# Graph layer with edge sums: the found rows of a superblock are turned after the first look-up of the next one, in four parts

## What was changed

`turn_ranks(t)` stands in the loop now, after the first look-up of superblock t+1, and the first `sum_p` of the step stands behind it. The 16 transposes are cut into four parts of four. Each part fills one bank of `found[1]`; parts 2 and 3 use the banks of parts 0 and 1 again, so each waits until the split of the part before it in that bank is done. `found[0]` is left to the look-up. ScalarE rounds and VectorE splits in four parts of 500 elements; VectorE does so after the mask and the first two hot columns of superblock t+1. The turning of the last superblock stands behind the loop.

```diff
-        HALF_F = H // 2
+        TURNED = 4
+        PART_F = H // TURNED
+        def turned_ranks(i):
+            return found[1][:, i % 2 * BANK:(i % 2 + 1) * BANK].rearrange("p (f l) -> p f l", l=P)[:, :, 0:C]
...
                 def round_ranks(u):
-                    for i in range(2):
-                        act.wait_ge(ranks_turned, ps * (2 * SORTED) + u * 2 + i + 1)
-                        nc.scalar.copy(by_rank[:, 0, i * HALF_F:(i + 1) * HALF_F, :],
-                                       found[i][:].rearrange("p (f l) -> p f l", l=P)[:, :, 0:C]).then_inc(rank_top, 1)
+                    for i in range(TURNED):
+                        act.wait_ge(ranks_turned, ps * (TURNED * SORTED) + u * TURNED + i + 1)
+                        nc.scalar.copy(by_rank[:, 0, i * PART_F:(i + 1) * PART_F, :], turned_ranks(i)).then_inc(rank_top, 1)
...
-                round_ranks(0)
                 with act.Fori(0, SORTED - 1) as t:
+                    round_ranks(t)
                     for step in range(STEPS):
...
-                    round_ranks(t + 1)
+                round_ranks(SORTED - 1)
...
                 def split_ranks(u):
-                    for i in range(2):
+                    for i in range(TURNED):
...
-                split_ranks(0)
                 with dve.Fori(0, SORTED - 1) as t:
...
+                    dve.wait_ge(chosen, ps * (SORTED * ALL_WIDTHS) + t * ALL_WIDTHS + ALL_WIDTHS)
                     mark(u)
                     for step in range(STEPS):
                         if step:
                             choose(u, step - 1)
                         make_hot(u, step)
+                        if step == 0:
+                            split_ranks(t)
...
-                    split_ranks(u)
+                split_ranks(SORTED - 1)
...
-                def turn_ranks(u):
-                    for i in range(2):
-                        pe.wait_ge(chosen, ps * (SORTED * ALL_WIDTHS) + u * ALL_WIDTHS + ALL_WIDTHS)
-                        for f in range(HALF_F):
-                            last = nc.tensor.transpose(found[i][:, f * P:f * P + C], found_h[:, :, i * HALF_F + f], ident[0:C, 0:C])
+                def turn_ranks(u, chosen_all):
+                    pe.wait_ge(chosen, chosen_all)
+                    for i in range(TURNED):
+                        if i >= 2:
+                            pe.wait_ge(rank_in, ps * (TURNED * SORTED) + u * TURNED + i - 1)
+                        for f in range(PART_F):
+                            last = nc.tensor.transpose(found[1][:, i % 2 * BANK + f * P:i % 2 * BANK + f * P + C],
+                                                       found_h[:, :, i * PART_F + f], ident[0:C, 0:C])
                         last.then_inc(ranks_turned, 1)
...
-                turn_ranks(0)
                 with pe.Fori(0, SORTED - 1) as t:
                     for step in range(STEPS):
-                        if step < 2:
-                            pe.wait_ge(rank_in, ps * (2 * SORTED) + t * 2 + step + 1)
                         look_up(t + 1, step)
                         if step == 0:
-                            pe.wait_ge(rank_in, ps * (2 * SORTED) + t * 2 + 2)
+                            turn_ranks(t, ps * (SORTED * ALL_WIDTHS) + t * ALL_WIDTHS + ALL_WIDTHS)
+                            sum_p((t + 1) * STEPS, t * 2 + 2, 0)
+                            pe.wait_ge(rank_in, ps * (TURNED * SORTED) + t * TURNED + TURNED)
                         for g in groups_unsorted(step):
                             unsort(t, g)
-                        bank_free(added_t, step, False)
-                        sum_p((t + 1) * STEPS + step, t * 2 + 2 + step // RP, step)
+                        if step:
+                            bank_free(added_t, step, False)
+                            sum_p((t + 1) * STEPS + step, t * 2 + 2 + step // RP, step)
...
-                    turn_ranks(t + 1)
+                turn_ranks(SORTED - 1, ps * (SORTED * ALL_WIDTHS) + SORTED * ALL_WIDTHS)
```

More of the change, by code:

```diff
@@ L423, in _ @@
                             sums_s(t, g)
-                sp.wait_ge(ranks_turned, ps * (2 * SORTED) + 2 * SORTED)
+                sp.wait_ge(ranks_turned, ps * (TURNED * SORTED) + TURNED * SORTED)
                 for dram, place in by_blocks(x, x_blocks, 0, QB):
@@ L778, in split_ranks @@
                 def split_ranks(u):
-                    for i in range(2):
[L781 to L786, removed]
+                    for i in range(TURNED):
+                        dve.wait_ge(ranks_turned, ps * (TURNED * SORTED) + u * TURNED + i + 1)
+                        dve.wait_ge(rank_top, ps * (TURNED * SORTED) + u * TURNED + i + 1)
+                        fs = slice(i * PART_F, (i + 1) * PART_F)
+                        nc.vector.tensor_tensor(by_rank[:, 1, fs, :], turned_ranks(i), by_rank[:, 0, fs, :], ALU.subtract).then_inc(rank_in, 1)
                 dve.wait_ge(top_done, ps + 1)
@@ L1034, in _ @@
                     for step in range(STEPS):
-                        if step < 2:
-                            pe.wait_ge(rank_in, ps * (2 * SORTED) + t * 2 + step + 1)
                         look_up(t + 1, step)
                         if step == 0:
-                            pe.wait_ge(rank_in, ps * (2 * SORTED) + t * 2 + 2)
+                            turn_ranks(t, ps * (SORTED * ALL_WIDTHS) + t * ALL_WIDTHS + ALL_WIDTHS)
+                            sum_p((t + 1) * STEPS, t * 2 + 2, 0)
+                            pe.wait_ge(rank_in, ps * (TURNED * SORTED) + t * TURNED + TURNED)
                         for g in groups_unsorted(step):
                             unsort(t, g)
-                        bank_free(added_t, step, False)
-                        sum_p((t + 1) * STEPS + step, t * 2 + 2 + step // RP, step)
+                        if step:
+                            bank_free(added_t, step, False)
+                            sum_p((t + 1) * STEPS + step, t * 2 + 2 + step // RP, step)
                         for g in SUMS[step]:
                             sum_s(t, g)
-                    turn_ranks(t + 1)
-                pe.wait_ge(rank_in, ps * (2 * SORTED) + 2 * SORTED)
+                turn_ranks(SORTED - 1, ps * (SORTED * ALL_WIDTHS) + SORTED * ALL_WIDTHS)
+                pe.wait_ge(rank_in, ps * (TURNED * SORTED) + TURNED * SORTED)
                 for step in range(STEPS):
```

## What the kernel has to compute

```python
h = jnp.maximum(_layernorm(x, axis=-1), 0.0)          # x: 12500 x 16
h = h @ W_node.T
rf = edge_attr_64 @ W_review.T                        # 400000 edges x 64
m = (h[src] + rf) * edge_weight1
out = x + jax.ops.segment_sum(m, dst, num_segments=12500)
```

## Baseline

| | |
|---|---|
| time, median of 3 runs | 2005.44 us (2003.98 to 2007.25) |
| profiled execution: its own time, span | 2002.07 us, 2000.3 us |
| PE busy | 1602.5 us (80%) |
| DVE busy | 1566.0 us (78%) |
| POOL busy | 1391.7 us (70%) |
| ACT busy | 895.5 us (45%) |
| chain that ended last | DVE 39%, issue 21%, PE 19%, DVEq 15%, ACT 4% |
| mean granted TensorE clock | 0.88 |

### Profiler output for the unedited kernel

One profiled execution on the slowest core, in us unless ns is written; L12 is line 12 of the kernel. 1 busy time (PEld: TensorE's weight loads), 2 busy tenths in 40 slices (PEclk: granted clock), 3 DMA queues, 4 the chain that ended last, 5 costly groups with the idle time before them and its releaser, 6 DMA issues.

```text
span 2000.3 us, 75085 instructions
## 1 busy us (share of the span) xinstructions
PE 1602.5 (80%) x23874; PEld 1565.7 (78%) x23874; DVE 1566.0 (78%) x3975; ACT 895.5 (45%) x3561; POOL 1391.7 (70%) x1301
## 2 busy tenths in 40 slices
PE   0117798887979988798988989898887988989776
PEld 0117798887979888798987889888787988989764
DVE  5987788887878878787887878888787887878844
ACT  1202254444445544444544545444444544444452
POOL 3625777777777777777677767767776776767720
PEclk9658899998989989898998989899898998989855
DMA  3503344453443544445344444544444544444622
GB/s 116 92 12 98 83 99 105 94 115 86 111 104 88 116 90 104 100 92 122 85 107 100 92 105 99 115 93 93 107 99 92 112 102 100 97 98 110 107 49 43
DMA packets 512172, 191.43 MB, mean 96 GB/s; under 512 B 472234, under 2 KB 495359, under 8 KB 511479
## 3 DMA queue, kind: packets, MB, share of 16 engines
q1 hardware_dynamic: 469361, 173.64, 37.5%
q0 software_dynamic: 40000, 10.32, 4.6%
q10 hardware_dynamic: 2368, 2.02, 0.4%
HBM read 182.96 MB, written 2.89 MB: 93 GB/s over the span
## 4 chain that ended last, share of the span: by engine, by line
DVE 39%; issue 21%; PE 19%; DVEq 15%; ACT 4%; DMA 2%; ACTq 0%; SPq 0%
DVE big L742 16%; PE found L979 8%; PE seg L1014 5%; DVE mid L746 4%; DVEq L763 4%; DVEq L771 4%; DVE perm L757 3%; DVE hit_p L746 2%; DVE big L702 2%; PE found L987 2%; DVE big L737 2%; ACT mid L545 2%; DMA big<-in_dst_dram 2%; PE seg L1005 2%; DVE acc L767 2%
## 5 line engine op out<-in xcount | busy, mean ns | idle before, releaser
L487 POOL DMA_INDIRECT vals_p<-h_ext,idx_t x1250 | 1376.7, 1101 | 521.5 <-issue 364.7
L979 PE MATMUL found<-table,big 128*128 128x128 f16 (+4 forms) x15360 | 864.6, 221 | 83.9 <-DVE big L702 28.9
L979 PEld LDWEIGHTS found<-table,big 128*128 128x128 f16 x15360 | 840.5, 104 | 96.5 <-issue 95.4
L545 ACT ACTIVATE sel_p<-hit_p,wgt_t 128x64 f32<-128x64 f16 x1250 | 325.6, 335 | 891.6 <-DVE hit_p L746 891.6
L742 DVE COPY_PREDICATED big<-mask,found 125x128 f32<-125x128 uint8 x1440 | 434.7, 302 | 217.8 <-DVE big L742 13.7
L1014 PE MATMUL seg<-mid 128*96 128x64 f32 x3750 | 401.7, 267 | 115.7 <-ACT mid L558 115.5
L1014 PEld LDWEIGHTS seg<-mid 128*96 128x96 f32 x3750 | 378.1, 182 | 128.4 <-ACT mid L545 77.6
L545 ACT ACTIVATE mid<-mid,wgt_t 128x64 f32<-128x64 f16 x1875 | 468.1, 332 | 14.5 <-DVE mid L746 14.5
L702 DVE TENSOR_SCALAR big<-low_all,own 128x2004 f16<-128x2004 f16 x484 | 337.9, 741 | 11.5 <-DMA low_all<-low_dram 11.5
L1005 PE MATMUL seg<-sel_p,vals_p 128*80 128x64 f32 x2500 | 236.0, 244 | 0.0
L1005 PEld LDWEIGHTS seg<-sel_p,vals_p 128*80 128x80 f32 x2500 | 214.7, 161 | 0.1
(11 more groups left out here) (128 smaller groups left out, 315.3 us busy)
## 6 DMA issues: line engine op xcount, KB each, us to landing
low_all<-low_dram SPq DMA_DIRECT2D x120, 501.0 KB
mid<-in_edge_attr_dram SPq DMA_DIRECT2D x375, 160.0 KB
vals_p<-in_edge_attr_dram SPq DMA_DIRECT2D x250, 160.0 KB
vals_p<-h_ext,idx_t POOLq DMA_INDIRECT x1250
big<-in_src_dram SPq DMA_DIRECT2D x1, 1562.5 KB
big<-in_dst_dram SPq DMA_DIRECT2D x1, 1562.5 KB
big<-in_edge_weight_dram SPq DMA_DIRECT2D x1, 1562.5 KB
h_ext<-mid SPq DMA_DIRECT2D x2, 781.2 KB
```

What stands on the lines that cost most here:

```text
L487: pool.indirect_dma_start(vals_p[:, q % RP, j, R:F], None, h_ext, bass.IndirectOffsetOnAxis(ap=idx_t[:, q * J + j:q * J + j + 1], axis=0), ...
L545: last = nc.scalar.activation(sel[:, j, :], hit[:, j, :], ACT.Copy, scale=wgt_t[:, bass.ds(tile + j, 1)])
L979: last = nc.tensor.matmul(found[x % 2][:, r * P:r * P + n], hot[:, x // 2 % 2, a, col:col + P], rows, start=(a == 0 and part == 0), stop=( ...
```

## On the chip

New time over old: 1.0171, so slower.

| | before | after |
|---|---|---|
| time, median | 2005.6 us (2003.43 to 2007.25, 8 runs) | 2039.51 us (2038.48 to 2041.1, 8 runs) |
| span of the profiled execution | 2000.3 us | 2037.5 us |
| DVE busy | 1566.0 us (78%) | 1572.6 us (77%) |
| PE busy | 1602.5 us (80%) | 1614.4 us (79%) |
| chain that ended last | DVE 39%, PE 19% | DVE 43%, PE 11% |

The ratio is 1.0171 (95% interval 1.0159 to 1.0182): the kernel is slower by 34 us, or 2.4 us for each of the loop's 14 turns. Here is the timeline of one turning after the change, the answer to the earlier trace rows: start, length, engine, line, count, and the idle time before.

The account below looks back on a forecast made before the run. VectorE was taken to set the pace at the turning: 1.4 to 1.8 us at each of 15 turnings, 21 to 27 us, less at most 6 us of removed waits and slack, about 16 net: 2021 us, 8 in 10 between 2006 and 2036.

Parts of the forecast that it names:

- The direction: Whole kernel: slower at chance 0.75, within 0.2% at 0.1, faster at 0.15.
- VectorE sets the pace at the turn between superblocks: From the 2.53 us pair of splits to the next superblock's first choice, VectorE sets the pace and meets almost no wait.
- The wait for the bank: VectorE's split of part 2 stalls 1.0 to 1.4 us; with part 3 and extra splits, 1.4 to 1.8 us a turning.
- Parts 0 and 1 were ready in time: At VectorE's later splits, parts 0 and 1 should be ready, with their rounding hidden.
- The idle time of 1.87 us before the mask stays as it is: VectorE's 1.87 us idle before the mask was put down to issue, with no change in it counted.
- Removed waits and slack give some of it back: Removed waits and slack in later steps take at most 6 us off the 21 to 27 us of loss.
- TensorE's idle time costs little and filling it gains little: TensorE's 48.7 us wait for the last choice costs little, as VectorE does not wait for the look-up that follows.
- The strongest way to the other side: Earlier look-ups fill TensorE's gaps, its clock holds up, VectorE's delay is absorbed: 1 us gained a turning, 1991 us; faster 0.15.

## Review

### Why the prediction missed

The kernel went from 2005.6 to 2039.5 us, 34 us slower, where 2021 us was forecast (2006 to 2036). The direction was right. The size was short by half, because one of two costs was left out.

**VectorE sets the pace at the turn between superblocks: right.** One turning, from the last choice of a superblock to the first of the next, takes 15.03 us after the change and 12.10 us before, with the same work of VectorE in it. In the 105 us behind it VectorE gets through the same work in both kernels. With 1.02 us of other work put between the splits, VectorE's splits waited 11.9 us less and the kernel took 11.1 us less.

**The wait for the bank: right.** The forecast was 1.4 to 1.8 us a turning: part 2 is turned only when part 0 is split, and VectorE has one split of 0.67 us to fill the time. In the turning looked at, the four splits and their waits take 3.97 us against 2.53 us, 1.44 us more. Over 13 turnings the splits waited 19.6 us for ScalarE, before 3.3 us. Parts 0 and 1 were ready in time, as forecast.

**The idle time of 1.87 us before the mask stays as it is: wrong, and this is the step that failed.** The prediction listed it as a fixed piece of VectorE's way and gave its change no term in the sum. It is what is left of a longer gap at the jump back to the loop's head, in which the engine goes on with what was issued ahead of the jump. The gap itself was 2.77 us before and 3.17 us after in the two turnings looked at. Before the change the splits ran in it, the last of them 1.20 us long; after it, an addition of 0.28 us. So the idle time before the mask went from 22.9 to 41.9 us over 13 turns, 19 us more, which is the missing half. Runs show it:

- With the splits alone moved behind the jump, in two parts and with no bank used twice, the idle time was 39.9 us and the kernel 17 us slower than before (2022.9 against 2006.0 us). VectorE also waited 8.9 us for the first look-up in that kernel, so the 17 us of time are not the idle time's alone.
- With the change made and the splits put back ahead of the jump it was 34.2 us (last instruction 0.67 us).
- With the change made and the mask put ahead of the jump (1.23 us) it was 27.5 us.
- The added wait before the mask, tried alone in the kernel before, made 1.7 us of idle time and 0.1% of time.
- In the first turn of the changed loop, which is entered without a jump back, the idle time before the mask was 0.16 us.

The Trainium skill's page "Runtime: NRT & Kernel Launch", section "Instruction fetch mechanics", says that instructions are fetched ahead in sequence only, and that a taken branch to a target outside the window held makes the engine wait for a fetch. The trace agrees in that each gap of about 3 us stands at VectorE's loop head; that it is a fetch no run here shows.

**Removed waits and slack give some of it back: half right.** The prediction took 21 to 27 us of new waiting, less at most 6 us, down to 16 us, which is near the low end of that sum. The splits' wait grew by 16.3 us net (19.6 less the old 3.3), so this term came out at its size, but not by slack: a turn of the loop took 2.74 us more on average, and 2.71 us of that are the two idle times, so later steps absorbed next to nothing.

**TensorE's idle time costs little and filling it gains little: right.** It now does the first look-up ahead of the last choice. With the splits alone moved, VectorE waited 8.9 us for that look-up, and after the change it did not; that is the whole use of the new order that the runs show. The strongest way to the other side, a clock that holds up, went the opposite way. In the turning looked at, the granted clock was 0.61 where it had been 0.88. TensorE had waited 5.73 us between parts 1 and 2, and the 64 matmuls of the next look-up took 5.10 us at 0.54, near the lower level (1.2 of 2.4 GHz), where they had taken 2.88 us at 1.00. VectorE did not wait for them: its next choice began 5.19 us behind the first, as before the change.

The main cause of the measured outcome is two idle times of VectorE, which sets the pace at the turning. It lost the splits that had covered part of its loop's jump (19.0 us more idle time), and it got a wait for banks used twice (16.3 us more). Together they are 35.3 of the 37.2 us by which the profiled executions differ. What is not settled is why, with the mask put ahead of the jump, other waits of VectorE grew by 6.5 us, so that 14.4 us less idle time behind the jump gave only 5.6 us.

### What to carry to other kernels

In this kernel the idle time put down to issue at a loop's head was not a constant: it was the gap of the jump less the work that was issued ahead of it. Before moving work across the jump of the engine that sets the pace, add to the idle time what of that work ran on behind the jump, less what will run there instead. Here that gives 1.18 us a turn of the 1.46 us measured. And where a buffer is used twice in a chain over three engines, give the engine that sets the pace other work between the two halves, and not only the other half's instruction.

### What the runs showed of the hardware that was not expected

The idle time of VectorE behind its loop's jump, as totals of the waits view over 13 turns, against the last instruction issued ahead of the jump: 41.9 us, 3.2 a turn (0.28 us addition); 34.2 us, 2.6 a turn (0.67 us split, behind a wait); 27.5 us, 2.1 a turn (1.23 us mask); 22.9 us, 1.8 a turn (1.20 us split). It varied from 2.96 to 3.78 us between turns of the kernel after the change. Idle time and last instruction add up to 3.5, 3.3, 3.3 and 3.0 us. In the kernel before, in the 3 of 13 turns where both splits ran without a gap (2.31 us), the idle time was lowest, 1.01 to 1.30 us:

```profile
359.77 2.31 DVE L784 TENSOR_TENSOR by_rank<-found,by_rank 128x1000 f16<-128x1000 f32 x2
363.09 1.23 DVE L727 TENSOR_TENSOR mask<-digit_now,digit 125x1024 uint8<-125x1024 f16 x1 [1.01 <-issue]
```

So the work that ran behind the jump was 1.46 us a turn on average before the change and 0.28 us after it, which is 1.18 us of the 1.46 us of added idle time. The added wait made 0.13 us a turn when tried alone. The rest, about 0.15 us, stays open.

TensorE shows such gaps as well, one before the first look-up of a turn of its loop (2.46 us) and one five matmuls ahead of its end (1.37 us).
